# One core, two attention and two expert layers: products weighed on ScalarE in the first attention, and a new order in the second

## What was changed

In the first attention (l = 0) the call of `weigh` on VectorE goes. ScalarE has a new function, `weigh_rows`, that multiplies the product of each of the group's four graphs by its inverse row sums, in four operations of 128x128, between `rectify` and `exp_logits`; `invert_sums` now waits for the row sums themselves. In the second attention TensorE issues `logits` in unit 2 instead of unit 3, and VectorE's small operations of `first`, `second`, `weights` and `place` are spread over other units.

```diff
--- before.py
+++ after.py
@@ -657,9 +657,9 @@
                             elif u == 2:
                                 project(t, j)
                                 summands(t, j)
+                                logits(t)
                             else:
                                 scores(t, j, u)
-                                logits(t)
                             mix(t, j, u)
 
                 if l:
@@ -774,6 +774,16 @@
                         act.activation(ex[j % 2][:, :], hp[j % 2][:, :], ACT.Exp,
                                        bias=minus_one[:, :]).then_inc(ex_done, 1)
 
+                def weigh_rows(t, j):
+                    if there(t, 4, NQ):
+                        k = j % 2
+                        act.wait_ge(rinv_done, t - 3)
+                        act.wait_ge(o_done, t - 3)
+                        for g in range(QG):
+                            c = slice(g * P, (g + 1) * P)
+                            ins = act.activation(hp[k][:, c], O_[k][:, c], ACT.Identity, scale=rinv[:, g:g + 1])
+                        ins.then_inc(hp_done, 1)
+
                 def scale_rows(t):
                     if l == 0 and there(t, 0, NQ):
                         act.wait_ge(rstd, t + 1)
@@ -799,6 +809,7 @@
                         copy_pT(t, j, 0)
                         copy_xT(t, j)
                         rectify(t, j, 0)
+                        weigh_rows(t, j)
                         exp_logits(t)
                         exp_less(t, j)
                         copy_h(t, j)
@@ -945,7 +956,11 @@
                 def invert_sums(t, j):
                     if not there(t, 4, NQ):
                         return
-                    dve.wait_ge(o_done, t - 3 if l == 0 else NQ + (t - 3) * QG)
+                    if l == 0:
+                        dve.wait_ge(p_done, t - 3)
+                        wait(dve, hp_done, t - 4)
+                    else:
+                        dve.wait_ge(o_done, NQ + (t - 3) * QG)
                     dve.reciprocal(rinv[:, 0:QG * H], rowsum[j][:, 0:QG * H]).then_inc(rinv_done, 1)
 
                 def weigh(t, j):
@@ -1097,7 +1112,6 @@
                         invert_sums(t, j)
                         maxima(t, j, 0)
                         take_logits(t)
-                        weigh(t, j)
                         first(t, 0)
                         negated_leaky_max(t, j, 0)
                         place(t, 0)
@@ -1139,39 +1153,39 @@
                                 first(t, 0)
                             elif u == 1:
                                 first(t, 3)
-                                first(t, 4)
+                            elif u == 2:
+                                first(t, 6)
                                 weights(t, 0)
-                            elif u == 2:
-                                first(t, 7)
-                                place(t, 0)
                             else:
-                                second(t, 2)
-                                place(t, 3)
+                                second(t, 1)
+                                weights(t, 3)
                             maxima(t, j, u)
                             if u == 0:
                                 first(t, 1)
                             elif u == 1:
                                 weigh(*late[0:2])
-                                first(t, 5)
+                                first(t, 4)
+                            elif u == 2:
+                                first(t, 7)
                                 weights(t, 1)
-                            elif u == 2:
-                                second(t, 0)
-                                place(t, 1)
-                                weights(t, 3)
+                                place(t, 2)
                             else:
+                                second(t, 2)
+                                elu(*late[0:2])
                                 second(t, 3)
-                                elu(*late[0:2])
                                 place(t, 4)
                             negated_leaky_max(t, j, u)
                             if u == 0:
                                 row_stats(t, 0)
                                 first(t, 2)
                             elif u == 1:
-                                first(t, 6)
+                                first(t, 5)
+                                place(t, 0)
+                                place(t, 1)
+                            elif u == 2:
+                                second(t, 0)
                                 weights(t, 2)
-                            elif u == 2:
-                                second(t, 1)
-                                place(t, 2)
+                                place(t, 3)
                                 row_stats(t, 1)
                                 row_moments(t)
                                 add_eps(t)
```

## The computation

```python
x = x + elu(softmax(where(adj > 0, leaky(s1 + s2), -9e15)) @ (ln(x) @ W))   # attention, 1 head
x = x + top2_experts(ln(x))    # gate, top 2 of 8 experts, 128 -> 256 -> 128, relu
x = x + elu(...)               # attention again, 4 heads of 32
x = x + top2_experts(ln(x))    # the same with gelu
```

## Where the time went without the edit

| what | value |
|---|---|
| median of 3 runs | 1437.12 us (1435.85 to 1439.72) |
| the profiled execution | 1437.84 us, its span 1436.0 us |
| PE (TensorE matmul) busy | 1252.8 us, 87% |
| PEld (TensorE weight load) busy | 1151.1 us, 80% |
| DVE (VectorE) busy | 1216.2 us, 85% |
| ACT (ScalarE) busy | 1010.3 us, 70% |
| POOL (GpSimd) busy | 850.8 us, 59% |

### Profiler output for the unedited kernel

How to read it: one execution, slowest core, us unless ns; L and a number is a source line. 1 busy time by engine, 2 the same in 40 slices (tenths; PEclk the granted TensorE clock), 3 DMA queues, 4 the chain that set the end, 5 groups by cost and what they waited for, 6 DMA issues and landing times. The chain is left out here.

```text
span 1436.0 us, 37967 instructions
## 1 busy us (share of the span) xinstructions
PE 1252.8 (87%) x10418; PEld 1151.1 (80%) x10418; DVE 1216.2 (85%) x4845; ACT 1010.3 (70%) x3609; POOL 850.8 (59%) x865
## 2 busy tenths in 40 slices
PE   5898888718999999968999999899894499999997
PEld 3787777608999999956777777777784499999997
DVE  3899999848999999956798888889876499999997
ACT  3877777405666666639998999989881366666665
POOL 2277777875555555554457677677656455555554
PEclk9999999758999999979999999999975699999999
DMA  7811111111222222247000000000000122222221
GB/s 191 179 36 36 36 36 33 43 47 43 73 64 72 68 73 70 60 120 197 1 9 24 17 24 24 17 24 22 18 24 31 51 66 66 71 70 70 70 74 34
DMA packets 114412, 82.08 MB, mean 57 GB/s; under 512 B 23239, under 2 KB 105691, under 8 KB 114208
## 3 DMA queue, kind: packets, MB, share of 16 engines
q1 hardware_dynamic: 96096, 45.38, 12.8%
q0 software_dynamic: 18112, 34.27, 6.9%
HBM read 43.44 MB, written 39.66 MB: 58 GB/s over the span
## 5 line engine op out<-in xcount | busy, mean ns | idle before, releaser
L841 ACT ACTIVATE hh<-bank,wst 128x128 f32<-128x128 f32 x1240 | 353.7, 368 | 185.1 <-PE bank L694 185.1
L694 PE MATMUL bank<-xsT,wst 128*128 128x128 f32 x2480 | 331.0, 277 | 0.0
L706 PE MATMUL bank<-experts,hh 128*128 x2480 | 328.7, 276 | 1.2 <-ACT hh L841 1.1
L454 POOL DMA_INDIRECT rows_by_pair<-X,idx_rows x256 | 254.8, 995 | 116.1 <-issue 67.4
L694 PEld LDWEIGHTS bank<-xsT,wst 128*128 128x128 f32 x2480 | 304.8, 194 | 0.0
L706 PEld LDWEIGHTS bank<-experts,hh 128*128 128x128 f32 x2480 | 302.7, 192 | 1.7 <-issue 1.7
L758 ACT ACTIVATE ps<-es,negm 128x128 f32<-128x128 f32 x640 | 249.4, 404 | 11.6 <-DVE es L942 11.6
L476 POOL DMA_INDIRECT out_dram<-yo,xs x155 | 160.8, 1037 | 144.5 <-issue 80.7
L476 POOL DMA_INDIRECT between_blocks<-yo,xs x155 | 162.0, 1045 | 139.1 <-DVE yo L1250 74.6
L408 POOL TENSOR_TENSOR X<-X,neghalf 128x8 f32<-128x8 f32 (+1 forms) x77 | 118.3, 1536 | 147.0 <-DVE X L916 146.4
L594 PE MATMUL bank<-hsb,pT 128*128 128x32 f32 (+1 forms) x1280 | 179.4, 287 | 0.8 <-ACT pT L768 0.8
(11 more groups left out here) (142 smaller groups left out, 2340.7 us busy)
## 6 DMA issues: line engine op xcount, KB each, us to landing
xs<-rows_by_pair SPq DMA_DIRECT2D x310, 66.5 KB
X<-in_x_dram SPq DMA_DIRECT2D x32, 256.0 KB, 3.9
X<-between_blocks SPq DMA_DIRECT2D x32, 256.0 KB, 3.7
experts<-in_L_ffn_W_dram SPq DMA_DIRECT2D x32, 128.0 KB, 2.5
rows_by_pair<-X,idx_rows POOLq DMA_INDIRECT x256
between_blocks<-yo,xs POOLq DMA_INDIRECT x155
out_dram<-yo,xs POOLq DMA_INDIRECT x155
rows_by_pair<-no_row SPq DMA_DIRECT2D x1, 1862.0 KB, 15.0
```

The costliest lines, as they stand in the source:

```text
L454: pool.indirect_dma_start(rows_dram, bass.IndirectOffsetOnAxis(ap=idx_rows[l][:, n:n + 1], axis=0), X[:, n, :], None).then_inc(scattered, 16)
L694: mm = pe.matmul(HH_[k][:, c * P:(c + 1) * P], wst[k][:, c // 2, (c % 2) * P:(c % 2 + 1) * P], xsT[k % 2][:, :], start=True, stop=True)
L706: mm = pe.matmul(y, hh[k % 2][:, 2 * e + c, :], w2_c.rearrange("p a d -> p (a d)"), start=(c == 0), stop=(c == 1))
L841: ins = act.activation(hh[k % 2][:, c, :], HH_[k][:, c * P:(c + 1) * P], func, bias=wst[k][:, c // 2, HID + c % 2:HID + c % 2 + 1])
```

## Timing with the edit

The edit saved 1.7% of the run time.

The changed kernel takes 1412.40 us (median of 4 runs, 1411.73 to 1415.49) against 1436.55 us for the kernel before (4 runs). The ratio is 0.983, its 95% interval 0.981 to 0.985. That is 24 us less, inside the predicted range.

A forecast was written before the change was run, and what follows sets the result against it. VectorE was taken to pace the first attention; in the second its waits held up ScalarE, the limit once they go. From 1437 us, 8 us and 20 us off gave 1409 us, range 1396 to 1424.

The forecast's parts named there:

- 8 us were expected from the first attention: First attention: moving the multiplication from VectorE to ScalarE gains 0.25 us a step over 32 groups, 8 us.
- 20 us from the second: Second attention: removing VectorE's waits for logits and exponentials lets ScalarE's idle time come back, 20 us counted.
- VectorE's two waits: Second attention: VectorE waits 13.1 us for logits and 22.1 us for exponentials; ScalarE then waits 25.1 us for maxima.
- six tenths of it: Second attention: 20 us counted of at most 34 us, as TensorE is nearly as full as ScalarE.
- a third of its saving would be lost to the ranks: First attention: steps with ranks return only a third of VectorE's 0.68 us, as the 0.46 us wait grows.
- something for ScalarE: First attention: unsized deduction for ScalarE, now nearly full, leaving 0.25 us a step.
- at most 7.7 of 8.0: First attention: ScalarE needs about 6.2 + 1.56 = 7.7 us a step, still under the step's 8.0 us.
- The way to the other side: First attention: ScalarE delays exponentials, 0.5 us a step (+16 us); second's waits only move; near 1450 us; slower 0.04.

## Looking back

### Why the prediction was right, and where it was wrong

The forecast was 1409 us (1396 to 1424) and the time is 1412.4 us. The sum came out, but not by its terms: 8 us were expected from the first attention and 20 us from the second; the first gave nothing and the second gave more. That the two misses nearly cancel is luck.

**The main cause.** It is VectorE's new order in the second attention. With it alone the kernel took 1411.75 us against 1438.78 us, 27.0 us less, and the maxima of that stage took 395.4 us where they had taken 421.4 us. In the order before, VectorE asked for the exponentials of the chosen logits before ScalarE, which works there almost without a gap, had come to them. VectorE stood still for 22.1 us of 320 us, and its maxima, which ScalarE needs, came late in every second step; with the new order this wait is 0.0 us. Of ScalarE's 25.8 us of waits for the maxima, 10.6 us lie in the units right behind it, the largest single part. The other 15.2 us lie in other units, and the new order, which also spreads the small operations of the choice of experts, took most of them away as well (4.9 us were left in all). No run moved the operation that asks for the exponentials alone, so how the 27.0 us divide between this wait and the spreading is not shown.

**The second attention: mechanism right, size too small.** It was said that VectorE's two waits reappear as ScalarE's wait for the maxima, 1.07 us a step or at most 34 us, and that six tenths of it, 20 us, would come back. ScalarE's wait fell from 25.8 us over 94 units to 4.5 us over 95, and the maxima of the stage took 26.7 us less (421.4 to 394.7), eight tenths of that limit. The discount was for TensorE, busy 36.59 us of 40 before and 37.41 after in the window from 840 to 880 us; TensorE had more room than I gave it. The steps now take 12.6 us on average where they took 13.6 us, and ScalarE at 39.40 us of 40 is the limit, as was said.

**The two waits did not count alike.** The prediction took both as one sum. With TensorE's logits moved alone the kernel gained only 5.5 us (1433.25 against 1438.78). With VectorE's order alone the wait for the logits stayed at 9.3 us, and yet the maxima of the stage took only 0.7 us longer than in the whole change (395.4 against 394.7). ScalarE then waited 4.9 us for the maxima, nearly as in the whole change (4.5): in the new order VectorE has room for the wait for the logits.

**The first attention: the step that failed.** It was said that VectorE, busy 37.90 us of 40, sets the pace, that a third of its saving would be lost to the ranks (TensorE's count of the rows for each pair of experts, which VectorE waits for in every second step), and that 0.25 us a step, 8 us, would remain after "something for ScalarE". With ScalarE's four operations alone the kernel took 1440.58 us against 1438.78, ratio 1.002 (1.0004 to 1.0036). Two things were mis-sized.

The first is that one gain was multiplied by all 32 groups. Starts of VectorE's `es` (the leaky scores, one operation a step) give the length of the steps:

| | from the 1st to the 8th | a pair of steps, mean from the 8th to the 28th | from the 28th to the 32nd |
|---|---|---|---|
| before | 47.4 us | 16.00 us | 28.9 us |
| after | 50.1 us | 15.69 us | 29.5 us |
| three of ScalarE's four operations left out, from the 5th on | 49.0 us | 15.38 us | 29.2 us |

In the steady part a pair of steps gets 0.31 us shorter, 3.1 us over ten pairs, where 0.25 us a step would be 0.50. In the first seven steps 2.7 us are lost, and 0.6 us at the end. A part of the 2.7 us is ScalarE's: VectorE has little to choose and place there and stands still for ScalarE's `rel` (the rectified scores) ahead of the third to the fifth `es`, 0.3 to 0.9 us each after and at most 0.4 before, so that the same operations lengthen the step. But 2.0 us of it lie in one step, 10.7 us long where it was 8.7, in which TensorE's granted clock fell to 0.50 (1.2 GHz) for 3.4 us from 60.9 us on. TensorE had been busy 4.35 us of the 5 us ahead of that (4.73 in the kernel before, where the clock did not fall). The stretch in the kernel before and after (stretch, length, busy time of PE, PEld, DVE, ACT and POOL, PEclk, DMA share, GB/s):

```profile
60.00:65.00 5.00, 4.32 (x31) 3.36 (x29) 4.76 (x19) 4.42 (x16) 1.64 (x1) 1.00 0.59 147
60.00:65.00 5.00, 4.68 (x26) 4.61 (x27) 4.25 (x26) 4.04 (x11) 1.64 (x1) 0.66 0.65 169
```

With the four operations alone the clock fell a step earlier, at 53.8 us, and there that step took 9.0 us where it was 7.2, while the next one, without the fall, took 9.0 where it was 8.7. In the four traces with ScalarE's operations the clock first fell at 45.4 to 60.9 us, in the four without them at 72.2 to 81.4 us. Whether the change brings the fall forward, or it only happened so, is not shown.

The second is the price of the ranks. VectorE's wait for them grew from 4.6 to 12.0 us in 160 us, 0.74 us in each step that has ranks, more than the 0.68 us that were saved there and not two thirds of them. So the steps with ranks became longer, 9.04 to 9.19 us on average in the steady part, and only the others shorter, 6.97 to 6.50 us. The timeline of the kernel after shows how the wait arises (start and duration in us):

```profile
174.78 0.40 ACT L758 ACTIVATE ps<-es,negm 128x128 f32<-128x128 f32 x1
...
176.32 1.27 ACT L791 ACTIVATE xn<-X 128x128 f32<-128x128 f32 x4
...
177.62 0.17 DVE L1001 TENSOR_TENSOR lg<-bank,X 128x32 f32<-128x32 f32 x1
...
177.73 0.63 PE L518 MATMUL bank<-ident,xn 128*128 128x128 f32 x4 [0.60 <-ACT xn L791]
...
178.19 0.27 PE L631 MATMUL bank<-pc,lower 128*128 128x252 bf16 x1
...
178.30 0.60 PE L633 MATMUL bank<-pc,onesb 128*128 128x224 bf16 x8
...
178.94 0.39 DVE L1092 TENSOR_TENSOR slm<-bank,base 128x224 f32<-128x224 f32 x1 [1.05 <-PE bank L633]
...
182.86 0.40 ACT L758 ACTIVATE ps<-es,negm 128x128 f32<-128x128 f32 x1 [0.61 <-DVE es L953]
```

ScalarE's exponentials and the scaled rows (xn) end at 177.59. Only then can TensorE transpose them, and the ranks queue behind the transposes: they start at 178.19, though the logits (lg) have been there since 177.79. VectorE waits 1.05 us for the ranks (L1092), and its next `es` and ScalarE's next exponentials (182.86) follow from there. The queue is 0.4 us of that wait; the rest is the time that the ranks themselves take. The multiplication on VectorE had covered a part of this (the wait was 0.46 us each before). With the ranks issued ahead of the transposes the wait fell to 0.80 us each, but the transposes and ScalarE came later, and the first attention ended 6.4 us later.

ScalarE did not become the pace by itself. Its work came to 35.91 us of 40, some 7.0 us in a step of 7.85, and was seen as at most 7.7 of 8.0. With three of its four operations left out, 0.78 us a step less for ScalarE, a step of the steady part became 0.16 us shorter, a fifth of that. Of the 1.36 us that VectorE was relieved of in a pair of steps, 0.74 us went to the wait for the ranks and 0.31 us came back; how the rest divides is not shown.

**The duration was bounded well.** The four operations were put at no more than 1.56 us; they take 1.15 us together in the trace of the kernel after, at 385 ns each, as they overlap. The Trainium skill, page "ScalarE: Activation LUTs", section "What ACT_TABLE_LOAD costs", states that an operation with one per-partition operand takes about 280 ns plus 0.833 ns for each element, and that operations back to back overlap by about 93 ns. For 128 elements that is an estimated 387 ns, and the trace agrees with its 385 ns. By the page four would take an estimated 1.27 us; the four scalings of `xn`, which read SBUF, take that here (1.26 to 1.27 us), and the four multiplications, which read PSUM, take 1.15 us, so there the measurement decides.

**The way to the other side** that was named, ScalarE's operations delaying its own exponentials by 0.5 us in every step of the first attention, happened in part: that stage gained nothing, and the four operations alone cost 1.8 us and not 16. Its second half, that the waits of the second attention would only move, did not happen.

### What to carry to other kernels

A wait costs what the engine behind it has no slack for: follow it to the engine that then stands still, and count the idle time there, not at the wait. Where a full engine produces a small result late in its unit, ask for the result a unit later on the other side; the new order of VectorE that did so, and spread its other small operations, was worth 27 us here. Moving work from a full engine to one with room pays only in the steps in which the first is full: count the first and last steps of a pipeline apart, and look at what the removed work had been covering. Here that was a wait for another engine, which grew by 0.74 us where 0.68 us of work went.

### What the runs showed of the hardware that was not expected

VectorE's small operation `negm` (128x4) took 167 ns on average before and 456 ns after (43.8 us over 96 against 15.7 us over 94), though nothing in it changed. Timeline of the kernel after:

```profile
846.72 1.71 DVE L944 SCALAR_TENSOR_TENSOR negm<-nmx 128x4 f32<-128x4 f32 x1
...
847.20 1.19 POOL L423 TENSOR_TENSOR X<-X,mn 128x512 f32<-128x512 f32 x1
```

The long ones end where GpSimd's addition ends: this one at 848.43, the addition at 848.39, and all 21 that take over 500 ns within 0.04 us of one. Both take two inputs from SBUF (`negm` reads `nmx` twice). In the kernel before another operation stood in that place, `oh`, at 1241 ns on average where it now takes 355 ns; its long ones end within 0.1 us of an addition's end. The Trainium skill, page "GPSIMD Engine Reference", section "1. Specifications", states that GpSimd's SBUF interfaces are shared with VectorE, with contention for VectorE instructions that have two SBUF inputs; the trace agrees with that, and no run here took the addition away to test it. These stalls come to an estimated 28 us of the 300 us (96 times the mean of 456 ns less the median of 161 ns). They cost little here: ScalarE stood still for the maxima for 4.5 us in that stretch. What they cost where VectorE is the limit is not shown.
